# Sums two units behind, an earlier split for direction two, and two table loads moved

**Profile.** One profiled execution on the slowest core, in us unless ns is written; L12 is line 12 of the kernel. 1 busy time (PEld: TensorE's weight loads), 2 busy tenths in 40 slices (PEclk: granted clock), 3 DMA queues, 4 the chain that ended last, 5 costly groups with the idle time before them and its releaser, 6 DMA issues. The chain is left out here.

```text
span 365.9 us, 6100 instructions; the slowest of 8 cores (361.1 to 365.9 us)
## 1 busy us (share of the span) xinstructions
PE 299.7 (82%) x2449; PEld 174.8 (48%) x2449; DVE 204.1 (56%) x321; ACT 120.2 (33%) x262; POOL 85.8 (23%) x70
## 2 busy tenths in 40 slices
PE   1899997955887848888789999999989939788983
PEld 1764476632433513444367454444545414656562
DVE  5989965789999989999967222122211210010113
ACT  1101153499998656674403310000010000000012
POOL 1000123014669996566622000000000000000000
PEclk9999998775999998999999899999999997999999
DMA  7999501999997070320007999999999999999980
GB/s 191 317 319 248 109 2 34 297 317 338 335 341 274 1 260 2 129 64 0 2 0 243 344 307 333 338 335 348 333 341 344 333 344 322 319 338 334 345 289 25
DMA packets 12324, 86.89 MB, mean 237 GB/s; under 512 B 1612, under 2 KB 2364, under 8 KB 3912
## 3 DMA queue, kind: packets, MB, share of 16 engines
q1 hardware_dynamic: 12140, 86.39, 72.8%
q10 hardware_dynamic: 156, 0.11, 0.1%
HBM read 86.27 MB, written 0.22 MB: 236 GB/s over the span
## 5 line engine op out<-in xcount | busy, mean ns | idle before, releaser
L942 POOL TENSOR_TENSOR flow<-flow,c_row 128x864 f32<-128x864 f32 x29 | 58.4, 2015 | 31.4 <-DVE flow L1067 28.2
L1067 DVE TENSOR_TENSOR_SCAN flow<-decay,psum 128x864 f32<-128x864 f32 x32 | 62.5, 1953 | 1.1
L642 PE MATMUL psum<-flow,ident 128*128 128x432 f32 x116 | 51.9, 572 | 10.2 <-POOL flow L942 9.8
L1495 ACT ACTIVATE ys<-psum 128x192 f32<-128x192 f32 x16 | 5.3, 331 | 138.2 <-PE psum L1435 138.2
L1539 DVE TENSOR_TENSOR share<-psum,owner 128x288 f32<-128x288 f32 x16 | 7.3, 457 | 75.7 <-PE psum L1443 75.7
L851 ACT ACTIVATE decay<-dt,a_neg 128x280 f32<-128x280 f32 x96 | 43.6, 521 | 13.0 <-DVE flow L1067 6.8
L1053 DVE TENSOR_TENSOR psum<-dtu,psum 128x864 f32<-128x864 f32 x32 | 33.9, 1061 | 3.9 <-PE psum L613 2.3
L642 PEld LDWEIGHTS psum<-flow,ident 128*128 128x128 f32 x116 | 21.3, 202 | 27.2 <-POOL flow L942 13.9
L1156 PE MATMUL psum<-early_slots,xs 128*16 128x384 f32 x252 | 33.1, 513 | 0.1
L1521 DVE COPY rows<-psum 128x384 f32<-128x384 f32 x16 | 8.9, 558 | 41.5 <-PE psum L1156 37.0
L1443 PE MATMUL psum<-ys,share 128*72 128x192 f32 x128 | 24.9, 338 | 7.1 <-ACT ys L1495 7.1
(11 more groups left out here) (227 smaller groups left out, 406.1 us busy)
## 6 DMA issues: line engine op xcount, KB each, us to landing
early_slots<-in_experts SPq DMA_DIRECT2D x42, 1152.0 KB, 29.7
late_slots<-in_experts SPq DMA_DIRECT2D x11, 1152.0 KB, 24.2
middle_slot<-in_experts SPq DMA_DIRECT2D x6, 1152.0 KB, 28.8
early_slots<-in_x_rest SPq DMA_DIRECT2D x3, 1512.0 KB, 19.4
w_slot<-in_experts SPq DMA_DIRECT2D x2, 1152.0 KB, 36.3
late_slots<-in_experts SPq DMA_DIRECT2D x2, 768.0 KB, 36.0
early_slots<-in_x_rest SPq DMA_DIRECT2D x2, 756.0 KB, 18.6
pack<-in_pack SPq DMA_DIRECT2D x1, 1201.5 KB
```

What stands on the lines that cost most here:

```text
L642: last = nc.tensor.matmul(bank(mem, Y_BANK[d] + a, HALF), mem.ident, half(flow(u), a), start=n == 0, stop=n == NS - 1, skip_group_check=True)
L942: nc.gpsimd.tensor_tensor(chunks(flow(u)), chunks(flow(u)), mem.c_row[u % C_ROWS].unsqueeze(1).broadcast_to([128, CH, T]), ALU.mult).then_ ...
L1067: nc.vector.tensor_tensor_scan(tile[:, order], mem.decay[u % DECAYS][:, order], in_psum()[:, order], 0.0, ALU.mult, ALU.add).then_inc(scan ...
```

**Old kernel.**

| | us |
|---|---|
| median of 3 executions (lowest, highest) | 368.32 (368.13, 369.0) |
| the profiled execution's own time | 367.69 |
| its span, slowest core (core 5) | 365.9 |
| spans of the eight cores | 361.1 to 365.9 |
| mean granted TensorE clock of the cores | 0.950 to 0.959 of full speed |
| busy: PE / DVE / ACT / POOL | 299.7 / 204.1 / 120.2 / 85.8 |

**Task.**

```python
def _mamba(h, ...):                       # once on h, once on h reversed
    u, z = split(h @ in_w.T)
    u = silu(causal_conv(u, 4 taps) + conv_b)
    dt, Bm, Cm = split(u @ xproj_w.T)
    dt = softplus(dt @ dt_w.T + dt_b)
    def step(hst, inp):                   # hst: 384 channels x 16 states
        dA = exp(dt_t[:, :, None] * A)
        hst = hst * dA + (dt_t * u_t)[:, :, None] * B_t[:, None, :]
        y = einsum('bdn,bn->bd', hst, C_t)
    y = (y + u * D) * silu(z)
    return y @ out_w.T
```

**Change tried.** TensorE adds the product of unit u - 2 in unit u until unit 16, the products of 15 and 16 in unit 17, and of u - 1 from there on. The wait for the last put-off bank moves ahead of the first sum of direction two. GpSimd takes the lower parts of direction two's B and C at units 4 and 5 in place of unit 12. ScalarE loads the Silu table in the stage before, after its square root, in place of at the mixer's start, and the Exp table before it copies the x-projection out of PSUM in place of after.

```diff
@@ patch stage, ScalarE
                 nc.scalar.activation(mem.rstd, mem.rstd, ACT.Sqrt).then_inc(std_ready, 1)
+                act.preload_act_table(ACT.Silu)
                 for half in range(2):
                     act.wait_ge(cols_made, half + 1)
@@
+LATE_SUMS = 17
 WHOLE_UNITS = 2 * NS - CH
@@ mixer stage, TensorE
+                def sums_due(u):
+                    if u < LATE_SUMS:
+                        return range(max(u - 2, 0), max(u - 1, 0))
+                    return range(u - 2 if u == LATE_SUMS else u - 1, min(u, WHOLE_UNITS))
...
-                    if u == NS + 1:
-                        pe.wait_ge(lazy_freed, len(LAZY))
                     if u > WHOLE_UNITS:
                         add_chunk(u - 1)
-                    elif u > 0:
-                        add_y(u - 1)
+                    for v in sums_due(u):
+                        if v == NS:
+                            pe.wait_ge(lazy_freed, len(LAZY))
+                        add_y(v)
@@ mixer stage, ScalarE
-                act.preload_act_table(ACT.Silu)
                 for c in range(CH):
                     start_conv(0, c)
...
                 silu_gate(0, 0)
+                act.preload_act_table(ACT.Exp)
                 keep_xd(0)
-                act.preload_act_table(ACT.Exp)
                 for c in range(CH):
                     size(c)
@@ mixer stage, GpSimd
                 for u in range(UNITS - 1):
                     z(u)
+                    if u == 4:
+                        pool.wait_ge(high_kept, 2)
+                        pool.wait_ge(lazy_freed, lazy("xd", 1, 0) + 1)
+                        pool.wait_ge(z_made, u + 1)
+                        chain.settle(pool, nc.gpsimd.tensor_tensor(mem.xd[1][0:SPLIT], mem.xd[1][0:SPLIT], mem.split[1], ALU.subtract))
+                    if u == 5:
+                        pool.wait_ge(z_made, u + 1)
+                        lower_parts(1)
...
-                    if u == 12:
-                        pool.wait_ge(high_kept, 2)
-                        pool.wait_ge(lazy_freed, lazy("xd", 1, 0) + 1)
-                        pool.wait_ge(z_made, u + 1)
-                        chain.settle(pool, nc.gpsimd.tensor_tensor(mem.xd[1][0:SPLIT], mem.xd[1][0:SPLIT], mem.split[1], ALU.subtract))
-                        lower_parts(1)
```

**Estimate beforehand.** The prediction took VectorE's multiply and scan, about 3.08 us per unit, to bound the mixer's units. It summed 2.3 us at the turn and 0.7 in the prelude to 3.0: 368.3 - 3.0 = 365.3 us, range 364.0 to 366.9.

**Outcome.** The edit hardly moved the run time (-0.39%).

| | before | after |
|---|---|---|
| median, us (lowest, highest; 20 executions each) | 369.0 (367.65, 381.0) | 367.87 (365.96, 373.92) |
| ratio, 95% interval | | 0.9961 (0.9943 to 0.998) |
| spans of the eight cores, us | 361.1 to 365.9 | 359.5 to 365.5 |
| VectorE, layernorm's scaling to first unit, us | 22.7 to 25.6 | 22.6 to 25.3 |
| VectorE, first to last multiply of the units, us | 98.5 to 99.2 | 97.0 on four cores, 98.5 to 98.7 on four |

A forecast was written before the change was run, and what follows sets the result against it.

The forecast's parts named there:

- Both the 1.65 and the 0.7 should go: 2.3 us.: Mixer's turn of directions: VectorE's 1.65 us wait for a B row and 0.7 for GpSimd's dt*u vanish, 2.3 us.
- The 0.7 us of row waits left in, "behind ScalarE's copies": Mixer units: two other row waits, 0.7 us together, come from put-off projections behind ScalarE's copies, not products, and stay.
- VectorE's next step can start at about 76.85: 0.7 us.: Prelude: with the Exp table's 1.28 us load hidden behind the x-projection, VectorE's step moves from 77.61 to about 76.85.
- The mixer's gain should pass to the end almost whole.: After the mixer: weights start at its end, 191.54, with DMA engines full from there, so 3.0 us reach the end.
- strongest way to the other side: Units 3 to 6: low TensorE clock makes rows late, 4 us of new waits outweigh the gain, 369.5 us; slower 0.04.

**Why the forecast gain was too large by a factor of two.**

The prediction forecast 3.0 us off (365.3), with a range of 364.0 to 366.9. The direction held. The change took 1.4 us off (ratio 0.9961, 0.9943 to 0.998), and its median of 367.87 lies outside the range. Of the 2.6 us between 365.3 and 367.87, 0.7 come from the base and not from the change: the forecast started from 368.3, the median of three executions, and in twenty the kernel before took 369.0.

**The main cause.** VectorE bounds the mixer's 32 units: where it waits for nothing they follow each other 3.09 us apart, its multiply and scan. In the traces the change holds a gain of 2.2 us in them, and on four of eight cores a loss of 1.5 to 1.7 us that eats most of it; the time is that of the slowest core. The gain comes from taking GpSimd's split of direction two (its four extra operations) out of unit 12. With that edit alone the kernel took 0.9913 of the time before (0.9879 to 0.9947, some 3.2 us), against 0.9961 with the whole change. The loss comes with the sums two units behind. They leave unit 1 without a sum, and TensorE stands 2.44 us there, where before it stood 0.41 us and then added. On 4 of 8 cores its clock then rose from 1.2 to 2.4 GHz only after the projection of unit 3 (at about 98 us on the slowest core); on the other four, and on all cores before, it rose ahead of it. On the four the projection took 3.09 us and not 1.64, and VectorE waited 1.9 to 2.4 us for the spread row of B that unit 5 multiplies by. Below this is called the late clock. In the traces of the four kernels that add a sum in unit 1 (the one before, the split moved alone, the tables moved alone, and the changed one with its sums one behind through unit 7), the projection took 1.64 us on 32 of 32 cores; in two that add none there and put nothing in its place, 3.09 on 5 of 16. Of the cores that entered their first unit at the low level alone it is 0 of 26 and 5 of 11.

**"Both the 1.65 and the 0.7 should go: 2.3 us."** Right for the turn: on cores without the late clock the units went from 99.2 to 97.0 us, 2.2 less. The forecast put this to both edits. Either frees the row wait, but not to the same worth. The split's move alone frees both waits, but for 0.4 us at unit 17 on two cores. With the split left at unit 12, the sums and the moved tables left the 0.7 us and gave no measurable gain (0.9992, 0.9962 to 1.0022).

**The 0.7 us of row waits left in, "behind ScalarE's copies".** Right: 0.44 and 0.23 us are there in every trace, on every core without the late clock.

**"VectorE's next step can start at about 76.85: 0.7 us."** This term was mis-sized. It is the start of VectorE's step behind the softplus' first exponential, once the Exp table is loaded earlier. The step did move, on the slowest core by the 0.7 us, but a core whose projections ran at the high clock had only 0.15 to 0.2 us of waiting there and gained 0.1 us (22.7 to 22.6 from the layernorm to the first unit), and one at the low clock gained 0.2 to 0.5 (25.5 to 25.6 without the tables moved, 25.1 to 25.3 with them). The forecast took the wait of the core where it was longest for that of all, and reckoned the operations from there on at their old durations, while GpSimd's now lay beside them: VectorE's 0.61 us became 0.85 on a core at the low clock, and on one at the high clock its next operation went from 1.06 to 1.47 while the first fell from 0.88 to 0.60.

**"The mixer's gain should pass to the end almost whole."** Right. From the last multiply of the units to the end took 182.8 to 186.8 us before and 182.8 to 184.9 after, median 184.0 and 183.9. The routing stage's first weight load on the slowest core began at 191.54 us before and 190.30 after: 1.2 us, about what the kernel gained in the median (in these two single executions the slowest cores' spans differ by 0.4 us).

**The step that failed.** The sum took the start of the units as unchanged. The forecast named this mechanism as its strongest way to the other side (no sum at unit 1, a clock that stays low longer, late rows in units 3 to 6) and then gave it nothing in the number. What the runs showed in its place is a wait of 1.9 to 2.4 us for unit 5's row on 4 of 8 cores. It is a matter of whether, not of how much: a core has no such wait or the whole of it, in each of the two traces without a sum in unit 1 at least one of eight had it, and the slowest core counts. The gain ahead of routing is then 2.2 + 0.1 = 2.3 us on a core with neither the late clock nor a long prelude, and on one with both it is 99.2 - 98.55 = 0.65 plus 0.35 in the prelude: 1.0 us for the slowest, within the 0.7 to 2.1 us of what was measured.

**Still open.** With the change's sums put one behind again through unit 7, no core of eight had the late clock; that edit touches units 1 to 8, so it doesn't by itself single out unit 1. Twelve transposes in unit 1 alone gave 97.0 us on all eight cores and 0.9939 (0.9911 to 0.9967); with seven, which left TensorE standing 0.95 us, three cores kept the late clock. That a filler does all that the sum did isn't settled: the trace with twelve holds no core with the slow prelude (25.1 to 25.3 us from the layernorm to the first unit) that went with the late clock on seven of seven cores in the traces without a sum or with seven transposes. Each kernel has one trace, and two cores with the same instructions differ, so why a core's clock rises late is not shown, only that it went with the missing sum. Whether the split alone (0.9913) is faster than the whole change, or than the change with its first sums put back (0.9934, 0.9907 to 0.9961), the intervals don't tell.

**What to carry to other kernels.**

When a change takes work off TensorE ahead of the moment at which its clock rises, look at what fills the stretch it left, on every core: one trace may show a core that got the clock in time. Ask of each edit of a bundle whether another already removes the same wait; here moving four short GpSimd operations gave the turn's gain but for 0.4 us on two cores, and rescheduling TensorE brought the only loss that the traces show. With a metric of the slowest core, count a cost that hits only some cores at its full size, and count a gain by what it gives the cores that set the end.

**What the runs showed of the hardware.**

VectorE and GpSimd stretch each other in the prelude. With the tables moved GpSimd's operation on two SBUF tiles took 1.26 us and not 0.72, and VectorE's next one, also with two SBUF inputs, 1.47 us and not 1.06; without the move it was VectorE's tensor_scalar that grew, to 0.88 us from the 0.61 that it takes with no GpSimd operation beside it. In the units nothing of the kind is seen: the multiply (one input in PSUM) stays at 1.06 us and the scan at 1.95 beside GpSimd's 2.0. The Trainium skill, page "SBUF — State Buffer", section "SBUF: two separate sides", says that the two engines share a port pair as an exclusive lock held for a whole instruction, on VectorE's side for operations in a two-port mode, and for those with two SBUF inputs against a GpSimd operation that reads SBUF. The stretched operations agree with that. Which of the two goes first isn't settled here: by the profile GpSimd's operation started 0.08 us ahead of VectorE's tensor_scalar (72.94 against 73.02 us), and it was GpSimd's that stretched.

The same six matmuls took 1.64 us at 2.4 GHz and 3.09 at 1.2. The level depended on the core and not on the program alone: two cores with the same instructions, 0.2 to 0.3 us apart, got the high clock between 93 and 94 us and at 98.
